# Row tiles of a normalisation added on GpSimd ahead of one averaging product per statistic

## The edit

GpSimd adds the two row tiles of `x` into the first row tile of `xc`, and, half by half, those of the squares into `var`. TensorE takes one product with the constant matrix per statistic, from that sum, and waits for `row_sums` in place of the semaphore of `x` or of the squares. The list of steps is unchanged. The core of the diff, which is made alike in `wide_projection` (p0, p1) and in `feed_phase` (p2, p3, p4):

```diff
+            for kind, m, b in steps:
+                if kind == "mean":
+                    n = ln_no[m, b]
+                    if m:
+                        pool.wait_ge(d_read, d_no["out", KT - 1, b] + 1)
+                    else:
+                        pool.wait_ge(x_summed, KT * (b + 1))
+                    if n:
+                        pool.wait_ge(scaled, 2 * n)
+                    nc.gpsimd.tensor_tensor(xc[:, 0, :], x[b % 2][:, 0, :], x[b % 2][:, 1, :], ALU.add)\
+                        .then_inc(row_sums, 2)
+                elif kind == "var":
+                    for n, half in enumerate(HALVES):
+                        pool.wait_ge(squared, 2 * ln_no[m, b] + n + 1)
+                        nc.gpsimd.tensor_tensor(var[:, half], sq[:, 0, half], sq[:, 1, half], ALU.add).then_inc(row_sums, 1)
+                elif geglu and kind == "scale" and ln_no[m, b] == 0:
+                    pad_values()
...
             def statistic(out, src):
-                for kt in range(KT):
-                    last = nc.tensor.matmul(out, pr.mean_ones[:], src[:, kt, :], start=(kt == 0), stop=(kt == KT - 1))
-                last.then_inc(d_tile, 1)
+                nc.tensor.matmul(out, pr.mean_ones[:], src, start=True, stop=True).then_inc(d_tile, 1)
...
                 elif kind == "mean":
-                    if m:
-                        pe.wait_ge(d_read, d_no["out", KT - 1, b] + 1)
-                    else:
-                        pe.wait_ge(x_summed, KT * (b + 1))
-                    statistic(free_d(step), x[b % 2])
+                    pe.wait_ge(row_sums, 4 * ln_no[m, b] + 2)
+                    statistic(free_d(step), xc[:, 0, :])
                 elif kind == "var":
-                    pe.wait_ge(squared, 2 * ln_no[m, b] + 2)
-                    statistic(free_d(step), sq)
+                    pe.wait_ge(row_sums, 4 * ln_no[m, b] + 4)
+                    statistic(free_d(step), var[:])
```

More of the change, by code:

```diff
@@ L291, in wide_projection @@
     z_hi_done, z_done, hi_done = sem("z_hi_done"), sem("z_done"), sem("hi_done")
+    row_sums = sem("row_sums")
     split_stored = [sem(f"split_stored{s}") for s in range(SPL)]
@@ L585, in _, with fill_constants @@
             lead.pad(pool)
[L586 to L592, removed]
+            def fill_constants():
                 nc.gpsimd.memset(fill_rows[:], 0.0).then_inc(fill_step, 1)
@@ L598, in _ @@
                                             channel_multiplier=1).then_inc(fill_step, 1)
+            for kind, m, b in steps:
+                if kind == "mean":
+                    if after:
+                        pool.wait_ge(x_summed[0], KT * (b + 1))
+                    else:
+                        pool.wait_ge(x_loaded[b % NX], 16 * (b // NX + 1))
+                    if b:
+                        pool.wait_ge(scaled, 2 * b)
+                    nc.gpsimd.tensor_tensor(xc[:, 0, :], x[b % NX][:, 0, :], x[b % NX][:, 1, :], ALU.add)\
+                        .then_inc(row_sums, 2)
+                elif kind == "var":
+                    for n, half in enumerate(HALVES):
+                        pool.wait_ge(squared, 2 * b + n + 1)
+                        nc.gpsimd.tensor_tensor(var[:, half], sq[:, 0, half], sq[:, 1, half], ALU.add).then_inc(row_sums, 1)
+                    if fill and b == 1:
+                        fill_constants()
+            pool.wait_ge(row_sums, 4 * B)
+            if after:
+                pool.wait_ge(x_summed[0], KT * B)
+                pool.wait_ge(ctx_split, KT * B)
+                lead.minus(pool, 0, 1)
+            else:
                 pool.wait_ge(fill_stored, 16)
@@ L635, in _ @@
                 elif kind == "mean":
-                    if after:
-                        pe.wait_ge(x_summed[0], KT * (b + 1))
-                    else:
-                        pe.wait_ge(x_loaded[b % NX], 16 * (b // NX + 1))
-                    statistic(free_d(step), x[b % NX])
+                    pe.wait_ge(row_sums, 4 * b + 2)
+                    statistic(free_d(step), xc[:, 0, :])
                 elif kind == "var":
-                    pe.wait_ge(squared, 2 * b + 2)
-                    statistic(free_d(step), sq)
+                    pe.wait_ge(row_sums, 4 * b + 4)
+                    statistic(free_d(step), var[:])
                 elif kind == "max":
@@ L971, in feed_phase @@
     z_hi_done, z_done = sem("z_hi_done"), sem("z_done")
-    u_hi, u_lo, hi_done = sem("u_hi"), sem("u_lo"), sem("hi_done")
+    u_hi, u_lo, hi_done, row_sums = sem("u_hi"), sem("u_lo"), sem("hi_done"), sem("row_sums")
     split_stored = [sem(f"split_stored{s}") for s in range(SPL)]
@@ L1314, in _, with pad_values @@
                 pr.clear_old(pool)
-            if attn:
+            def pad_values():
                 if before and geglu:
@@ L1322, in _ @@
                 nc.gpsimd.memset(pad[:, :, 16:17], 1.0).then_inc(pad_done, 1)
+            if attn and not geglu:
+                pad_values()
+            for kind, m, b in steps:
+                if kind == "mean":
+                    n = ln_no[m, b]
+                    if m:
+                        pool.wait_ge(d_read, d_no["out", KT - 1, b] + 1)
+                    else:
+                        pool.wait_ge(x_summed, KT * (b + 1))
+                    if n:
+                        pool.wait_ge(scaled, 2 * n)
+                    nc.gpsimd.tensor_tensor(xc[:, 0, :], x[b % 2][:, 0, :], x[b % 2][:, 1, :], ALU.add)\
+                        .then_inc(row_sums, 2)
+                elif kind == "var":
+                    for n, half in enumerate(HALVES):
+                        pool.wait_ge(squared, 2 * ln_no[m, b] + n + 1)
+                        nc.gpsimd.tensor_tensor(var[:, half], sq[:, 0, half], sq[:, 1, half], ALU.add).then_inc(row_sums, 1)
+                elif geglu and kind == "scale" and ln_no[m, b] == 0:
+                    pad_values()
             if before and attn:
```

## The program it belongs to

```python
def _ln(x, g, b):
    m = jnp.mean(x, axis=-1, keepdims=True)
    v = jnp.var(x, axis=-1, keepdims=True)
    return (x - m) * jax.lax.rsqrt(v + EPS) * g + b
# layer 0
x = attn(_ln(x, g1, b1), _ln(x, g1, b1)) + x
x = attn(_ln(x, g2, b2), context) + x
x = geglu_ff(_ln(x, g3, b3)) + x
# layer 1
x = attn(_ln(x, n1_g, n1_b), _ln(x, n1_g, n1_b)) + x
x = ffn(_ln(x, n2_g, n2_b)) + x
x = attn(_ln(x, n3_g, n3_b), context) + x
x = ffn(_ln(x, n4_g, n4_b)) + x
```

## The kernel as it stood

| what | us |
|---|---|
| median of 3 runs (3320.79 to 3333.06) | 3323.11 |
| the profiled execution | 3332.64 |
| its span | 3330.8 |
| TensorE (PE) busy | 3155.5 (95%) |
| VectorE (DVE) busy | 2274.9 (68%) |
| ScalarE (ACT) busy | 1807.2 (54%) |
| GpSimd (POOL) busy | 1089.0 (33%) |
| PE busy in 0 to 240 (p0 and the start of a0) | 214.26 |
| PE busy in 580 to 840 (mostly p1) | 257.64 |
| PE busy in 1890 to 2190 (mostly p2) | 270.72 |
| PE busy in 2480 to 2690 (mostly p3) | 179.14 |
| PE busy in 3225 to 3331 (p4) | 102.64 |

### Profiler output for the unedited kernel

The page is one execution under the profiler, slowest core; times in us unless marked ns, Lnnn a source line. Parts: engine busy times, 40 slices in busy tenths (PEclk is TensorE's granted clock), DMA queues, the critical chain, the costliest instruction groups (busy, mean ns, idle before and its releaser), DMA issues. The chain is left out here.

```text
span 3330.8 us, 48184 instructions
## 1 busy us (share of the span) xinstructions
PE 3155.5 (95%) x17084; PEld 1841.2 (55%) x17084; DVE 2274.9 (68%) x4098; ACT 1807.2 (54%) x3369; POOL 1089.0 (33%) x537
## 2 busy tenths in 40 slices
PE   8999997999989999999999899799898799999989
PEld 5744445888645555555555477533677444444357
DVE  5558774444567777777777565499665699999844
ACT  4445553444434444444444444378665288888864
POOL 1057770000157877787777500012100000000000
PEclk9999998999989999999999999889999699999999
DMA  6989968999976667766675522434726623333140
GB/s 243 345 231 242 242 175 318 360 358 338 283 158 159 148 147 159 163 148 148 155 167 118 206 72 105 144 112 142 260 82 222 214 74 98 102 95 104 57 149 26
DMA packets 367127, 588.80 MB, mean 177 GB/s; under 512 B 47152, under 2 KB 197216, under 8 KB 365736
## 3 DMA queue, kind: packets, MB, share of 16 engines
q1 hardware_dynamic: 361844, 582.43, 58.9%
q10 hardware_dynamic: 5044, 3.29, 0.4%
HBM read 344.19 MB, written 241.29 MB: 176 GB/s over the span
## 5 line engine op out<-in xcount | busy, mean ns | idle before, releaser
L2471 ACT ACTIVATE a_prob<-a_ring 128x512 f32<-128x512 f32 (+1 forms) x1088 | 552.0, 617 | 382.4 <-PE a_ring L2388 373.8
L2236 DVE TENSOR_REDUCE a_blk_max<-a_ring 128x1 f32<-128x402 f32 x992 | 502.3, 569 | 268.9 <-PE a_ring L2227 268.1
L1936 ACT ACTIVATE a_prob<-a_ring 128x512 f32<-128x512 f32 (+1 forms) x1088 | 582.6, 605 | 136.0 <-PE a_ring L1858 130.1
L2335 POOL TENSOR_TENSOR a_prob_sum<-a_prob,a_prob_sum 128x1024 f32<-128x1024 f32 x256 | 602.1, 2389 | 0.0
L1981 DVE TENSOR_REDUCE a_blk_max<-a_ring 128x1 f32<-128x402 f32 x1024 | 506.9, 568 | 33.1 <-PE a_ring L1845 26.4
L2404 PE MATMUL a_pv<-a_prob,a_v 128*64 128x512 f32 (+1 forms) x2176 | 506.5, 604 | 0.0
L2387 PE MATMUL a_ring<-a_q_stack,a_k_stack 128*128 128x512 f32 (+1 forms) x1088 | 455.6, 419 | 18.1 <-issue 12.7
L2388 PE MATMUL a_ring<-a_q_second,a_k_second 65*128 65x512 f32 (+1 forms) x1088 | 436.9, 402 | 0.0
L2335 POOL TENSOR_TENSOR a_prob_sum<-a_prob 128x1024 f32<-128x1024 f32 x128 | 302.6, 2375 | 309.1 <-DVE a_chunk_sum L2528 199.7
L1876 PE MATMUL a_pv<-a_prob,a_v 128*32 128x256 f32 (+2 forms) x4096 | 340.5, 406 | 13.6 <-ACT a_prob L1936 7.8
L1845 PE MATMUL a_ring<-a_k_stack,a_q_stack 63*128 63x402 f32 (+1 forms) x1280 | 281.8, 423 | 37.8 <-DMA a_q_stack<-q_lo_self 17.9
(11 more groups left out here) (274 smaller groups left out, 4852.7 us busy)
## 6 DMA issues: line engine op xcount, KB each, us to landing
a_k_stack<-k_hi_cross SPq DMA_DIRECT2D x96, 400.5 KB, 4.5
a_v<-v_cross SPq DMA_DIRECT2D x48, 768.0 KB
a_k_stack<-k_lo_cross SPq DMA_DIRECT2D x80, 400.5 KB, 5.9
a_k_second<-k_hi_cross SPq DMA_DIRECT2D x32, 801.0 KB, 12.4
v_cross<-p_v_sb SPq DMA_DIRECT2D x48, 512.0 KB
k_hi_cross<-p_split_hi SPq DMA_DIRECT2D x120, 200.0 KB, 3.6
k_lo_cross<-p_split_lo SPq DMA_DIRECT2D x120, 200.0 KB, 4.7
a_q_stack<-q_hi_self SPq DMA_DIRECT2D x64, 256.0 KB, 4.4
```

Source lines behind the costliest of these rows:

```text
L1936: nc.scalar.activation(prob[0:keys, tau % RC, m, :], ring[0:keys, score_place(e) % BANKS, :], ACT.Exp, scale=a.scale).then_inc(exp_done, 1)
L2236: return nc.vector.reduce_max(dst, bank[:, 0:a.blk], AX.X)
L2335: nc.gpsimd.tensor_tensor(prob_sum[:, h], prob_of(i * NCP + cp, h), other, ALU.add)\
L2471: nc.scalar.activation(prob_of(w, h)[0:keys, ch % 2, :], ring[0:keys, score_bank(e), :], ACT.Exp, scale=a.scale).then_inc(exp_done, 1)
```

## Timing with the edit

About level: a run takes 0.18% less time than it did.

| | median us | runs |
|---|---|---|
| before, over all its runs beside the change | 3326.69 (3318.18 to 3333.95) | 20 |
| with the change | 3321.36 (3315.84 to 3328.49) | 20 |

The ratio of the two is 0.9982, with a 95% interval of 0.9974 to 0.999: the change makes the kernel faster by 0.18%, some 3 to 9 us, best value 6 us. 23 us were forecast. (Ratios are given as recorded and differ from the quotient of the two medians by up to 0.07 points.) Part of the distance between 3300 us and 3321 us is in the starting point: the three runs that the prediction started from have a median of 3323 us, all 20 runs of that kernel have 3327 us.

What follows compares the result with a forecast made beforehand. TensorE was taken to bound the changed stages. Gains of about 4 (p0), 3 (p1), 10 (p2) and 7 us (p3), less 1 (p4), made 23 us: 3323 - 23 = 3300 us, range 3284 to 3320.

Steps and rivals of the forecast that it cites:

- three terms of the sum: Gains by stage counted from what the statistics save: p0 about 4 us, p1 3 us, p3 about 7 us.
- The price of a statistic: All changed stages: a statistic takes 1.72 us of TensorE's queue; halving saves 0.86 us, 56 times, 48 us in all.
- the added wait in p4: In p4 the mean will start about 0.9 to 1.4 us later, waiting for GpSimd's addition, for 0.86 us saved.
- p2, 10 us forecast: Stage p2: gains about 10 us, from the place of the statistics in the list of steps.
- p1 (the projections of the cross attention), 3 us forecast: Stage p1: all additions hidden, 7 us by count, taken as 3 because ScalarE waits there for stores.
- p0 (the first projections), 4 us forecast: Stage p0: gains about 4 us, as three of its four items are overlapped.
- p3 (the feed-forward stage behind the self attention of layer 1), 7 us forecast: Stage p3: gains about 7 us, from the place of the statistics in the list of steps.
- the means that stand one product behind their x gain little: Said of p2 and p3, with gains of about 10 and 7 us: such means gain little.
- p4 (the last stage), 1 us lost forecast: Stage p4: loses about 1 us; the mean starts later, the variance behind it saves perhaps 0.5 us.
- The way to the other side that was named: GpSimd's additions run slower than 1.28 us beside VectorE or hold it up; most statistics stall TensorE 1.5 us: 3359 us.

## Looking back

### Why the prediction was wrong

**The main cause.** The forecast was 23 us and the measured gain 6 us. The step that failed is the one that took what the statistics save for what a stage saves, in three terms of the sum. The statistics themselves brought 24.3 us in the traces. It was given back around them, in three of the five stages, by what stood just behind TensorE. Three experiments size this. With GpSimd's constants of p0 put back to their old place the kernel took 3315.16 us and not 3321.36 us, 6 us less. With p3 and p4 alone changed, it took 3329.15 us with means and variances summed ahead and 3323.53 us with the variances alone, 5.6 us less. With the loads of p1 cut, the change shortened that stage by 6.7 us and not by 0.2 us. And with the change made in one feed-forward stage alone (p2, the one behind the cross attention of layer 0) the kernel was faster by 0.22% (7 us), as much as with the change made everywhere (0.18%).

**The price of a statistic: right.** A product less was to save 0.86 us. A statistic that nothing holds up went from 1.72 us to 0.86 us. The forecast of the added wait in p4, 0.9 to 1.4 us, was right too: 3.33 us and not 1.94 us.

**p2, 10 us forecast: right inside, less at its end.** From its fifth matmul to its last the stage took 226.5 us and not 237.2 us, 10.7 us less. At the hand-over to the next attention TensorE then stood 1 to 3 us longer, for a reason that stays open.

**p1 (the projections of the cross attention), 3 us forecast: too much, it was 0 to 2.** The step "ScalarE waits there for stores, which TensorE will catch up with, so I take 3" named the right limit and took it too lightly. The DMA engines were busy 99% of p1 before and after. Eight halved statistics saved 6.9 us and longer distances elsewhere brought 6.3 us back, most of it TensorE's waits for VectorE's splits (7.4 us and not 2.0 us), which stand behind ScalarE and the stores. With some loads of p1 cut, the same change made p1 6.7 us shorter, in one profile of each kernel. That shows the full queue as the cause; in the full change with p0's constants put back p1 was 2 us shorter with its loads in place.

**p0 (the first projections), 4 us forecast: wrong, with the attention behind it it lost 4.** Two steps are missing from the sum. The first: the diff also moves GpSimd's fill constants, 8.5 us of work, to some 20 us earlier, where VectorE splits a weight from two SBUF inputs. Two splits took 5.02 us where they took 2.35 us, and TensorE stood 2.78 us behind them, and then ran 3.4 us at 1.2 GHz. With the constants put back and all else of the change kept, the kernel took 3315.16 us, 0.41% under the kernel before, and p0 with the attention behind it took 479.8 us against 484.1 us. The Trainium skill, "SBUF — State Buffer", section "Who interferes with whom", says that a VectorE instruction with two SBUF inputs contends with a GpSimd instruction that reads SBUF. The trace agrees: the slow one of the two splits, 3.88 us for 1.22 us, is the one that began 0.41 us behind the select, and the split that ran beside the memset kept its time (5.02 - 3.88 = 1.14 us). The second missing step: 479.8 us is no less than the 478.8 to 480.7 us of the unchanged kernels, so the 5 us saved on six statistics of p0 were lost even then. (The other two, of the first item, saved nothing from the start: the first product behind them came at 24.1 us, and at 23.4 to 24.0 us in the unchanged kernels.) In that profile TensorE stands longer than before in two places of p0, by 0.7 us and 1.1 us, the second time for a split of VectorE. It is still 2.5 us ahead of the mean of the five unchanged kernels at 138 us of the span and level with it at 284 us, inside the attention. What took these last 2.5 us is not isolated.

**p3 (the feed-forward stage behind the self attention of layer 1), 7 us forecast: wrong, 1 to 3 us lost.** The step "the means that stand one product behind their x gain little" was right in kind and too small, and it left out the clock. TensorE waited for the summed x 9.9 us in 7 waits, where it waited 1.2 us for x before. So the statistics of p3 brought 3.1 us and not 7, and slower products between them cost 5.0 us. The stretches at 1.2 GHz that begin in p3 add up to 31 to 38 us in the four profiles with it changed, and to 14 to 24 us in the three with it unchanged. With the means left as they were and the variances alone summed ahead, p3 took 236.8 us with 23.9 us at 1.2 GHz, against 241.3 us and 34.1 us with both. That the means cost more than they bring is shown by the stage and by the whole kernel, 3323.53 us against 3329.15 us; that the time at 1.2 GHz comes with them is shown by one profile of each. That a single wait of TensorE sets off a single fall is read from timelines only: behind a mean that waited 3.33 us the products stood 0.43 us apart, elsewhere 0.23 us, and the wait of 2.78 us in p0 had the same behind it, in both profiles that have this wait. The Trainium skill, "TensorE: Matmul & The Clock Gate", section "What's actually happening", has the array's clock at 1.2 or 2.4 GHz according to how busy TensorE has been. The traces agree, with these two distances.

**p4 (the last stage), 1 us lost forecast: right.** It took 122.3 to 122.5 us for 121.3 to 121.5 us, in all four profiles.

**The way to the other side that was named did not come.** GpSimd's additions took 1.28 us, as in the attention stages, and VectorE was busy 2268.7 us for 2274.9 us before. What held VectorE up in p0 were the moved constants, not the additions.

**What stays open.** Stage by stage the profile of the full change is some 3 us shorter than the unchanged ones, the accident at the start of p2 left out, and this profiled run was itself 2.6 us slower than the median of its 20. What single profiles of one kernel differ by is as much, so the 6 us cannot be split further.

### What to carry to other kernels

An engine that is busy 95% of the time is a bound only until the next one, and the next one can stand right behind it: where a queue shows 99% and another engine already waits for it, count a saving as next to nothing until a run with that queue relieved says otherwise. Work moved to an idle engine has a latency; put it ahead of a product only where the bounding engine's queue holds more other work than that. Count a new wait of TensorE of 2 to 3 us for itself and for the slower products that can follow it. A diff that makes room for the new work also moves old work: look up what runs beside it at its new place.

### What the runs showed of the hardware

- VectorE splitting a weight (128x1024, two inputs in SBUF) and GpSimd adding tiles of 128x1024 beside it hold each other up, and the same pair of streams has two outcomes. In six of eight profiles they took turns: two splits of 1.21 us took 3.3 and 3.4 us each, and two of GpSimd's additions 3.4 and 3.3 us and not 2.37 us. In the other two VectorE's split stood through six additions of GpSimd of 2.37 us in a row and took 14.93 us. What decides is not shown.
- In p0 the split took 3.88 us and not 1.22 us beside GpSimd's selects on 32x3204 (3.22 and 3.66 us and not 2.86 us), and kept its time beside a memset of the same tile.
- A wait of TensorE of 2.78 us had 3.4 us at 1.2 GHz behind it, in both profiles with this wait and in none of the six without it.
- Cutting 6.9 us from the statistics in the projections behind a full DMA queue changed the length of the stage by 0.2 us; cutting some loads from the same queue changed it by 5.1 us in the kernel before.
